# Attention on one core: exponential and max units on TensorE in pairs of two instead of alternating

**Trace summary.** One profiled execution on the slowest core, in us unless ns is written; L12 is line 12 of the kernel. 1 busy time (PEld: TensorE's weight loads), 2 busy tenths in 40 slices (PEclk: granted clock), 3 DMA queues, 4 the chain that ended last, 5 costly groups with the idle time before them and its releaser, 6 DMA issues.

```text
span 277.7 us, 5896 instructions
## 1 busy us (share of the span) xinstructions
PE 242.9 (87%) x1899; PEld 151.1 (54%) x1908; DVE 214.0 (77%) x419; ACT 181.2 (65%) x299; POOL 121.4 (44%) x209
## 2 busy tenths in 40 slices
PE   7879699899989999999999999988778885788854
PEld 6535355677456656567676656745444453445432
DVE  0299997778977796978878888765469999899972
ACT  2453874201789876576967858587599885789840
POOL 9211244450111265574756222246216895476430
PEclk9999999999999999999999999999999999999995
DMA  7973679899533443242443332000000100101111
GB/s 236 309 250 114 181 230 249 254 325 280 224 108 96 118 114 104 77 115 61 115 117 96 96 89 71 4 1 1 2 0 20 35 25 19 39 19 38 38 38 38
DMA packets 44824, 30.15 MB, mean 109 GB/s; under 512 B 3952, under 2 KB 44544, under 8 KB 44800
## 3 DMA queue, kind: packets, MB, share of 16 engines
q1 hardware_dynamic: 42912, 28.53, 34.2%
q10 hardware_dynamic: 1888, 1.32, 1.5%
HBM read 21.31 MB, written 8.39 MB: 107 GB/s over the span
## 4 chain that ended last, share of the span: by engine, by line
PE 46%; DVE 18%; issue 12%; ACT 7%; POOL 7%; DMA 4%; SPq 2%; ACTq 1%; DVEq 1%; POOLq 0%
PE banks L897 9%; PE banks L884 8%; PE banks L861 7%; PE banks L822 4%; PE banks L934 4%; PE banks L1041 4%; DMA x_all<-in_x 4%; DVE q_stack L1308 3%; POOL xn L573 3%; DVE neg_max L1187 2%; ACT split L687 2%; PE banks L910 2%; DVE bn_all L1121 1%; ACT k_stack L752 1%; PE banks L926 1%
## 5 line engine op out<-in xcount | busy, mean ns | idle before, releaser
L687 ACT ACTIVATE split<-banks 128x512 f32<-128x512 f32 x128 | 72.8, 594 | 40.0 <-PE banks L884 39.6
L1187 DVE TENSOR_REDUCE neg_max<-banks 128x2 f32<-128x512 f32 x128 | 84.2, 685 | 17.0 <-PE banks L861 16.1
L884 PE MATMUL banks<-q_stack,k_stack 99*128 99x256 bf16 x256 | 49.1, 275 | 2.7 <-ACT split L687 1.8
L861 PE MATMUL banks<-k_stack,q_stack 97*128 97x256 bf16 x256 | 49.1, 272 | 2.1 <-DVE neg_max L1187 1.5
L1000 PE MATMUL banks<-c_tr,c_in 128*128 128x512 bf16 x119 | 31.1, 381 | 13.6 <-DVE q_stack L1308 7.5
L897 PE MATMUL banks<-split,xn 128*32 128x256 f32 x512 | 34.3, 385 | 0.7 <-ACT split L687 0.7
L884 PEld LDWEIGHTS banks<-q_stack,k_stack 99*128 99x128 bf16 x256 | 19.8, 98 | 23.1 <-ACT split L687 13.8
L573 POOL TENSOR_SCALAR xn<-k_stack 128x1024 bf16<-128x1024 f32 x16 | 16.7, 1043 | 31.5 <-ACT k_stack L752 31.5
L861 PEld LDWEIGHTS banks<-k_stack,q_stack 97*128 97x128 bf16 x256 | 24.1, 98 | 9.4 <-DVE neg_max L1187 3.7
L448 POOL TENSOR_SCALAR split<-rest 128x512 bf16<-128x512 f32 x16 | 11.9, 746 | 30.5 <-DVE rest L1145 30.3
L752 ACT ACTIVATE k_stack<-q_stack,round_col,hs 128x1024 f32<-128x1024 f32 x16 | 19.8, 1239 | 8.0 <-DVE hs L1320 7.9
(11 more groups left out here) (135 smaller groups left out, 421.1 us busy)
## 6 DMA issues: line engine op xcount, KB each, us to landing
k_parts<-split SPq DMA_DIRECT2D x8, 384.0 KB, 3.2
k_stack<-k_parts SPq DMA_DIRECT2D x16, 192.0 KB
k_stack<-k_parts SPq DMA_DIRECT2D x48, 64.0 KB
q_parts<-split SPq DMA_DIRECT2D x8, 384.0 KB, 3.7
q_stack<-q_parts SPq DMA_DIRECT2D x16, 192.0 KB
q_stack<-q_parts SPq DMA_DIRECT2D x48, 64.0 KB
out_x<-c_in SPq DMA_DIRECT2D x16, 128.0 KB, 1.7
c_in<-in_ctx SPq DMA_DIRECT2D x3, 512.0 KB, 10.2
```

The lines of the kernel that those rows point to most:

```text
L687: act.activation(probs[:, u, :], bank(2 + u % 2), ACT.Exp, scale=SCALE).then_inc(exp_done, 1)
L861: ins = pe.matmul(bank(max_bank(s, u))[:, k * S:(k + 1) * S], q_stack[0:K_MAX, slot, h, qt * P:(qt + 1) * P], k_stack[0:K_MAX, slot, h, :] ...
L884: ins = pe.matmul(bank(2 + u % 2)[:, k * S:(k + 1) * S], k_stack[0:K_EXP, slot, h, kt * P:(kt + 1) * P], q_stack[0:K_EXP, slot, h, :], sta ...
L1187: dve.tensor_reduce(neg_max[:, s.mod(2), u // 4, 2 * (u % 4):2 * (u % 4) + 2], bank(max_bank(s, u)).rearrange("p (k n) -> p k n", k=2), AX ...
```

**Timings so far.**

- time, median of 3 runs: 280.66 us
- profiled execution, its own time: 279.72 us
- span in the profile: 277.7 us
- TensorE matmuls busy: 242.9 us (87%)
- VectorE busy: 214.0 us (77%)
- ScalarE busy: 181.2 us (65%)
- exponential unit matmuls (L884), first and last start: 67.8 to 196.0 us

**Reference program.**

```python
# x: (8, 256, 256) f32; context: (8, 256, 256); 16 heads of 16; FFN 256 -> 1024 -> 256
def attention(q, kv, mask):
    qh, kh, vh = heads(q @ Wq.T + bq), heads(kv @ Wk.T + bk), heads(kv @ Wv.T + bv)
    a = einsum('bhqd,bhkd->bhqk', qh, kh) * 16 ** -0.5
    a = where(safe(mask), a, -inf)        # keys of mask 0 are left out, unless all are
    a = softmax(a); a = where(all_invalid, 0, a)
    return merge(einsum('bhqk,bhkd->bhqd', a, vh)) @ Wo.T + bo

def ffn(x):                               # bitlinear: rows in 8-bit steps, weights in -1, 0, 1
    g, u = bitlinear(x, w_gate), bitlinear(x, w_up)
    return bitlinear(square(relu(g)) * u, w_down)

x = x + attention(layernorm(x), ctx, mask)
x = x + ffn(layernorm(x))
```

**Patch.** In each pair of units, both exponential units are issued first and then both max units of the step after the next. The second weighing of the last step moves from behind unit 1 to behind exponential unit 1, ahead of max units 0 and 1; the output projection moves from behind max unit 3 to behind exponential unit 3, ahead of max units 2 and 3. What stands under `u == 2` and `u == 6` (`turn_max`, `turn_ternary`, the first weighing of the step) now comes behind the exponential pair and ahead of the max pair. The other engines' programs are unchanged.

```diff
@@ -951,12 +951,15 @@
             def step(n):
                 s, odd, ahead = At(n), n % 2 == 1, n + 2 < STEPS_B
                 for u in range(UNITS):
-                    exp_unit(s, u)
+                    if u % 2 == 0:
+                        exp_unit(s, u)
+                        exp_unit(s, u + 1)
                     if n == 0 and u == MAX_BANKS.index(5):
                         pe.wait_ge(v_stored, CHUNKS)
-                    if ahead:
+                    if ahead and u % 2 == 1:
+                        max_unit(s + 2, u - 1)
                         max_unit(s + 2, u)
-                    if u == 1 and n >= 1:
+                    if u == 0 and n >= 1:
                         weigh(s + -1, 1)
                     if u == 2 and n + 1 < STEPS_B:
                         turn_max(s + 1)
@@ -964,7 +967,7 @@
                         turn_x(At(0))
                     if u == 2 and not odd and n in TURN_STEPS:
                         turn_ternary(TURN_STEPS.index(n))
-                    if u == 3 and odd and n >= 3:
+                    if u == 2 and odd and n >= 3:
                         project_out(At(n // 2 - 1))
                     if u == 5 and n >= 1:
                         turn_o(s + -1)
```

**After the run.** Run time went up by 3.9%.

The changed kernel takes 291.96 us (median of 4 runs, 290.93 to 294.47) against 281.11 us before, a ratio of 1.0389 (95% interval 1.0336 to 1.0441): 10.9 us slower. Its profiled execution took 290.93 us.

A forecast was written before the change was run, and what follows sets the result against it. The prediction took TensorE, issuing almost without a pause, as the bound. It added 4 us for odd steps and 3.5 for even ones to 280.7 and took off 1: 287.2 us, predicted as 287, range 280.5 to 293.

The forecast's parts named there:

- TensorE bounds the stretch and has little slack: Between 70 and 190 us TensorE issues almost without a pause, busy 9.97 of ten microseconds from 140 on; little to win.
- Odd steps, 4 us for the projection ahead of maxes 2 and 3: VectorE idles through the projection, takes the seventh max about 1 us later; next step's max 1 waits 0.7 us, six steps.
- Even steps, 3.5 us for pairs behind a busy ScalarE, 0.5 us in each of seven: A pair's second exponential waits for ScalarE and holds back both maxes; six exponentials between weighings; 0.5 us in seven steps.
- 1 us off for waits that vanish after a ternary copy: After a ternary turn, maxes 0 and 1 and exponential 1 stop waiting: -1 us.
- The other side: Weighings before max 0 give VectorE 1 us more, pairs keep ScalarE supplied: 279 us; faster by over 0.5% given 0.14.

**Why the prediction was right in direction and range, and short in size.**

The kernel became 10.9 us slower (281.1 to 292.0 us) where I had forecast 6.5 us, 287.2 us from 280.7, within a range of 280.5 to 293.

**The main cause** is where the first weighing of a step (the sixteen matmuls of exponentials with values) now stands: ahead of max units 6 and 7 instead of between them. VectorE takes max 6 first and only then normalises the attention output, for which the transpose at the end of every even step waits. TensorE's matmuls waited 7.1 us for that in six even steps, and not at all before. With the normalisation moved ahead of that reduction on VectorE, and TensorE's order left as changed, the stretch from the first to the last exponential fell from 138.6 to 131.3 us, where it had been 127.9 before the change, and the kernel took 286.2 us (282.2 to 286.5); the trace of that kernel lost another 1.3 us in its last even step to half clock, which the changed kernel's did not. The same edit without the change did nothing (280.5 against 280.6 us). That weighing moved alone, in the old alternating order, took 290.8 us.

**TensorE bounds the stretch and has little slack: right.** A wait put on it went straight into the time: 7.3 us of the stretch came back with a wait of 7.1 us. In each of the six steps the distance between the transposes on either side of the wait fell by 1.35 us.

**Odd steps, 4 us for the projection ahead of maxes 2 and 3: wrong, the step that failed.** The delay it argued from was there: in one odd step VectorE took max unit 7, the last of the step, 7.3 us after the projection started (149.67 to 156.98), before 5.7 us (142.17 to 147.85), and the projection itself 0.5 us sooner after the attention transpose. But I charged max 1 of the next step with 0.7 us of it, though I had named what hides it. Its weight load waited 0.30 us in the changed kernel and 0.20 before: the weighings ahead of it had given VectorE time. With the projection alone put back the stretch fell by 1.5 us, and the kernel took 290.9 us.

**Even steps, 3.5 us for pairs behind a busy ScalarE, 0.5 us in each of seven: right in mechanism, wrong in place.** I had argued it from exponential unit 5, whose wait stayed at 0.31 us. The pair that costs is that of exponential units 6 and 7, in front of the weighing, whose second waited 0.88 us where ScalarE has a ternary copy. It costs nothing in the first three even steps, 0.8 us in each of the three with such a copy, 0.3 us in the last one, and some 0.7 us in one odd step, where ScalarE has other work between: about 3.2 us, so the size came near by luck. With the normalisation ahead, putting unit 7 behind that weighing took the stretch from 131.3 to 127.6 us and the kernel to 281.0 us; 1.3 us of that difference are not the pair's, but a stretch of half clock in the one trace (a weighing of 1.94 us instead of 1.07).

**1 us off for waits that vanish after a ternary copy: right in sign, smaller, not isolated.** From the output transpose of an odd step to that of the even step behind it, the three steps with a ternary copy took 7.77, 7.77 and 7.58 us in the changed kernel and 7.88, 7.87 and 7.79 before, 0.4 us less in all; with the normalisation moved ahead they took 7.58, 7.57 and 7.58, 0.8 us less.

**What was left out** is the largest part: the wait of the attention output's transpose, for which the sum had no term, brought 7.3 of the 10.7 us. That the total still fell into the range owes more to the range's width than to the sum, in which 4 us stood for the 1.5 of the odd steps and nothing for this. I traced what the new order does to exponentials and maxes, and to the engines' backlog, but not to the other work queued behind a max. I read the two weighings ahead of max 0 as time for VectorE to catch up; the first of them made it idle. The hint was in the timeline of before: the normalisation ended at 155.04 us and the transpose started at 155.10, with nothing to spare.

**The other side**, 279 us if the new waits fell into slack, came nowhere near; with two more edits, the normalisation ahead of max 6 and exponential unit 7 behind the weighing, the new order is only as fast as the old one (281.0 against 280.8 us).

**What to carry to other kernels.**

When one engine's order is changed, follow the other engines' programs too: list for each what stands behind the work that will come later, and who waits for it. Work that starts exactly when its input ends is where the next delay goes. And where a small shift in order costs much, a reorder on the waiting engine may give it back without touching the bounding one: here one block of VectorE's program brought 7.3 us. Before a difference between two traces is put down to an edit, compare the granted clock step by step: here 1.3 us of what seemed an edit's gain were clock.

**What the runs showed of the hardware.**

- An engine sat idle with ready work behind a wait. VectorE idled for 1.79 us ahead of max 6, while the sums of the normalisation, second in its program, had lain in PSUM for over 2 us. The Trainium skill, "Perfetto Trace Analysis", section "Tensor Engine Instruction (MATMUL, LD_WEIGHTS)", states that ScalarE, VectorE and GpSimd take their queued instructions strictly first in, first out; the trace agrees: the normalisation ran only after the reduction (145.09, then 145.69).
- TensorE's matmul rows hide part of a wait. Unit 7 waited 0.88 us on its weight load and 0.60 us in its matmul row. Two matmuls show 0.39 us and four 0.61 us, so two add 0.22 us, and by that estimate the last's end is shown some 0.17 us past its issue slot. The steps agree: where the wait of unit 7 shows as 0.60 us the step is 0.77 us longer (4.55 against 3.78), and where one of 1.19 us went, it is 1.36 us shorter (4.55 to 3.19). The same section of the Trainium skill says that the end of a matmul in the profile is an estimate; that fits.
- The weight loads' idle time can also show more than there is. Behind a weighing the next exponential's load shows 0.41 us of idle time put down to ScalarE, while the matmul follows 1.00 us after the weighing's start, whose own row is 1.07 us long. Before the change, of 12.4 us of such idle time on L884 (76 to 190 us) the matmuls show only 1.8 us.
- A max unit's first matmul starts 0.43 us before VectorE's reduction of that unit (144.66 to 145.09).
- Half clock came and went within one trace. With the normalisation ahead, TensorE's granted clock was 0.54 from 191 to 192 us, 0.50 from 192 to 194 and 1.00 again from 194.5 on; two transposes stood 3.55 us apart there and 2.28 us with the same order at full clock. It had waited 1.58 us, until 190.04, and issued again at 1.00 before the clock fell. The changed kernel had the same wait of 1.58 us, until 196.89, and kept 1.00, so the wait alone does not decide it; why the clock fell stays open.
